# A fused eight-stage transformer kernel: three batches in flight in the first stage, set-up inside it, split value products, and zero products

**Profiler page.** One profiled execution on the slowest core, in us unless ns is written; L12 is line 12 of the kernel. 1 busy time (PEld: TensorE's weight loads), 2 busy tenths in 40 slices (PEclk: granted clock), 3 DMA queues, 4 the chain that ended last, 5 costly groups with the idle time before them and its releaser, 6 DMA issues. The chain is left out here.

```text
span 1698.3 us, 29077 instructions
## 1 busy us (share of the span) xinstructions
PE 1507.7 (89%) x11161; PEld 1279.2 (75%) x11161; DVE 1021.0 (60%) x1500; ACT 706.4 (42%) x1259; POOL 201.1 (12%) x210
## 2 busy tenths in 40 slices
PE   5776769999988979977478999999999999997998
PEld 3454548788867869956367999999998988776997
DVE  4654346777888866635566555655555555336665
ACT  1344115454544444523134444544544444224543
POOL 3231003000069800000000000000000000000000
PEclk9999779999998979987589999999999999998999
DMA  5110134212110033200131010111101120023331
GB/s 170 37 55 19 50 129 135 113 52 106 65 82 2 2 113 108 86 26 1 62 104 43 37 37 37 38 62 47 37 37 47 63 62 1 1 74 120 113 115 54
DMA packets 27777, 107.99 MB, mean 64 GB/s; under 512 B 5670, under 2 KB 7846, under 8 KB 23142
## 3 DMA queue, kind: packets, MB, share of 16 engines
q1 hardware_dynamic: 24486, 98.24, 17.2%
q0 software_dynamic: 2624, 7.77, 1.6%
q10 hardware_dynamic: 560, 0.46, 0.1%
HBM read 106.00 MB, written 0.46 MB: 63 GB/s over the span
## 5 line engine op out<-in xcount | busy, mean ns | idle before, releaser
L1903 PE MATMUL psum<-a_r_hi,a_p_store 125*128 125x256 f32 x1344 | 259.3, 278 | 1.4 <-issue 0.7
L1903 PEld LDWEIGHTS psum<-a_r_hi,a_p_store 125*128 125x128 f32 x1344 | 215.6, 188 | 7.9 <-issue 0.9
L2053 ACT CAST a_p_store<-psum 125x512 fp32r<-125x512 f32 x168 | 98.6, 587 | 284.8 <-PE psum L1919 284.7
L2179 DVE TENSOR_TENSOR a_p_store<-psum,a_p_store 125x512 fp32r<-125x512 f32 x168 | 116.2, 691 | 158.0 <-ACT a_p_store L2053 158.0
L1903 PE MATMUL psum<-a_r_lo,a_p_store 125*128 125x256 f32 x672 | 186.1, 277 | 0.0
L1123 ACT ACTIVATE c_feat<-psum 125x512 f32<-125x512 f32 x192 | 99.2, 603 | 93.1 <-PE psum L1020 90.9
L1256 DVE SCALAR_TENSOR_TENSOR c_w_all<-c_feat,c_mask_now,c_w_all 125x1024 f32<-125x1024 f32 x88 | 119.3, 1355 | 25.8 <-ACT c_feat L1123 22.3
L1880 PE MATMUL psum<-a_t_hi,a_q_hi 128*128 128x500 f32 x336 | 131.2, 446 | 3.0 <-issue 3.0
L1903 PEld LDWEIGHTS psum<-a_r_lo,a_p_store 125*128 125x128 f32 x672 | 126.6, 188 | 6.2
L2157 DVE TENSOR_REDUCE a_neg_max<-psum 128x1 f32<-128x1500 f32 x56 | 96.4, 1721 | 32.6 <-DVE a_inv L2171 19.5
L1880 PE MATMUL psum<-a_t_lo,a_q_hi 128*128 128x500 f32 x336 | 104.3, 392 | 0.0
(11 more groups left out here) (340 smaller groups left out, 3552.3 us busy)
## 6 DMA issues: line engine op xcount, KB each, us to landing
m_w<-in_m_pack SPq DMA_DIRECT2D x64, 448.0 KB, 3.3
c_ctx_t<-in_ctx_t SPq DMA_DIRECT2D x8, 1500.0 KB, 6.9
c_ctx_r<-in_ctx_r SPq DMA_DIRECT2D x8, 1500.0 KB
a_raw<-in_ctx_t SPq DMA_DIRECT2D x8, 1500.0 KB
a_raw<-in_ctx_r SPq DMA_DIRECT2D x8, 1500.0 KB
a_w<-in_a_w SPq DMA_DIRECT2D x32, 256.0 KB, 2.7
w_o<-in_w_o SPq DMA_DIRECT2D x1, 2048.0 KB, 17.8
f_w<-in_f_w SPq DMA_DIRECT2D x2, 1024.0 KB, 5.9
```

The costliest lines, as they stand in the source:

```text
L1903: ins = pe.matmul(ps[:, 7, 0:D], p[:, t, :], v[:, t, :], start=(t == 0 and m == 0), stop=(t == KT - 1 and m == 2))
L2053: act.copy(p_hi[:, 4 * u:4 * u + 4, :].rearrange("p t n -> p (t n)"), ps[0:KP, 6, :]).then_inc(p_hi_ready, 1)
L2179: dve.tensor_tensor(p_lo[:, p4, :].rearrange("p t n -> p (t n)"), ps[0:KP, 6, :], p_hi[:, p4, :].rearrange("p t n -> p (t n)").bitcast(F32 ...
```

**Timings so far.**

| | before |
|---|---|
| median of three runs | 1695.46 us |
| profiled execution, its own time | 1700.07 us |
| its span in the trace | 1698.3 us |
| TensorE busy / VectorE / ScalarE / GpSimd | 1507.7 (89%) / 1021.0 (60%) / 706.4 (42%) / 201.1 us (12%) |
| mean granted TensorE clock | 0.946 |
| first transposes of the first normalisation | at 14.5 us |
| value and output products of the full attention | 1478.7 to about 1529 us |

**Reference program.**

```python
# layer 0 attention: 16 heads, each query sees a window of 9 context rows
x = x + window_attention(layernorm(x), ctx, seg_id, W_kvc, W_dq, W_uq, W_qr, W_uk, W_kr, W_uv, W_o)
x = x + lookup_ffn(layernorm(x), W1, W2)
x = x + memory_attention(layernorm(x), ctx)          # 1500 context rows
x = x + moe_1(layernorm(x), ...)                     # 16 experts
x = x + linear_attention(layernorm(x), ctx, ...)     # feature maps
x = x + fp8_ffn(layernorm(x), ...)                   # weights and rows rounded to fp8
# layer 3 attention: 16 heads of 128, full softmax over 1500 context rows
a = softmax((xn @ Wq) @ (ctx @ Wk).T / sqrt(128)) @ (ctx @ Wv)   # computed as (softmax @ ctx) @ Wv
x = x + a @ Wo
x = x + moe_3(layernorm(x), ...)                     # 8 experts
```

**Patch.** The set-up block is gone: its loads and fills stand in the first stage's streams, in another order of loads. The first stage turns rows three batches ahead, projects two ahead and scores one ahead, and its loops are written out; scores and maxima have two buffers. The output products of the first three pairs stand ahead of the last two batches' turned probabilities. In the full attention the value product is split too: ScalarE and VectorE split the whole weight tile and the head's mixed rows, and TensorE does three products for each. Products of a zero tile (128 x 128 by 128 x 512, bf16), read by nobody, are put at eight places.

```diff
+    def keep_busy(self, pe, n, bank=5):
+        for _ in range(n):
+            pe.matmul(self.psum[:, bank, :], self.idle[:, 0:P], self.idle[:, :], start=True, stop=True)
...
@@ window_attention, TensorE @@
-            def step(i, s, more=True):
-                b, after = 2 * i + s, (i + s, 1 - s)
-                if more:
-                    turn_rows(b + 1, *after)
-                    project(b + 1)
-                turn_probs(b)
-                if more:
-                    turn_keys(b + 1, 1 - s)
-                    score(b + 1, 1 - s)
-                mix(b, s)
...
-            pe.wait_ge(lat_ready, Z + B)
-            pe.wait_ge(comp_ready, 5)
-            for i in range(PAIRS):
+            def output(i):
+                pe.wait_ge(lat_ready, Z + 2 * i + 2)
                 for j in range(HH):
...
+            for b in range(B):
+                score(b + 1)
+                project(b + 2)
+                turn_keys(b + 1)
+                if b >= B - 2:
+                    output(b - (B - 2))
+                if b == B - 1:
+                    output(2)
+                turn_probs(b)
+                turn_rows(b + 3)
+                mix(b)
+            output(3)
...
@@ turn_rows, by table columns @@
-                pe.wait_ge(prob_t_ready, Z + 2 * (b - 1))
-                for c in range(3):
+                if b >= 2:
+                    pe.wait_ge(val_ready, Z + b - 1)
+                for c, done in ((2, 0), (0, 1), (1, 2)):
+                    if done and b >= 3:
+                        pe.wait_ge(prob_t_ready, Z + 2 * (b - 3) + done)
...
@@ ScalarE @@
+            for b in range(B):
+                exps(b)
+                latent_keys(b + 2)
+                values(b + 1)
+                turned_probs(b)
+                turned_rows(b + 3)
@@ VectorE @@
+            for b in range(B):
+                scored(b + 1)
+                normalise(b)
+                rotary_keys(b + 2)
+                turned_table(b + 3)
+                mixed(b)
...
@@ linear_attention @@
+            core.keep_busy(pe, 11)
             core.ln_tensor(pe, k_ln)
...
+            core.keep_busy(pe, 8)
@@ quantised_ffn: before the rows' turns, before the hidden rows' turns, at the end @@
+            core.keep_busy(pe, 24, bank=0)
...
+            core.keep_busy(pe, 22)
...
+            core.keep_busy(pe, 8)
@@ full_attention @@
+            core.keep_busy(pe, 22)
             core.ln_tensor(pe, k_ln)
+            core.keep_busy(pe, 10)
...
-            def value(n, i, s):
-                pe.wait_ge(w_in[s], DMA * (turns + i + 1))
+            def value(n, s):
+                pe.wait_ge(w_lo_ready, Z + H + n + 1)
+                pe.wait_ge(mixed_lo_ready, n + 1)
                 pe.wait_ge(v_lo_ready, Z + n - 1)
                 for c in range(DC):
-                    ins = pe.matmul(packed(ps[:, 2 + s % 2, 0:TOK]), w[:, s, c * P:(c + 1) * P],
-                                    q_all[:, c, :, bass.ds(n * S, S)], start=(c == 0), stop=(c == DC - 1))
+                    for m, (wt, x) in enumerate(split(w_parts, mixed_parts)):
+                        ins = pe.matmul(ps[:, 2 + s % 2, 0:TOK], wt[:, s, c * P:(c + 1) * P], x[:, s % 2, c, :],
+                                        start=(c == 0 and m == 0), stop=(c == DC - 1 and m == 2))
...
+            def split_outputs(n):                       # ScalarE; VectorE subtracts the same two
+                s = n % WS
...
+                act.copy(w_hi[:, s, :], w[:, s, :]).then_inc(w_hi_ready, 1)
+                act.wait_ge(mix_kept, Z + B * RT)
+                act.wait_ge(v_mm, Z + n - 1)
+                act.copy(mixed_hi[:, s % 2, :, :].rearrange("p c (b q) -> p c b q", b=B),
+                         q_all[:, :, :, n * S:(n + 1) * S]).then_inc(mixed_hi_ready, 1)
...
@@ moe, only in moe_1, at the end @@
+            if shared_gate:
+                core.keep_busy(pe, 8)
```

More of the change, by code:

```diff
@@ L318, in window_attention @@
         sem = core.sem
+        x_loaded = sem("w_x_loaded")
+        zeroed = sem("w_zeroed")
+        halves = sem("w_halves")
         idx_in = sem("w_idx_in")
+        down_in = sem("w_down_in")
         fold_in = sem("w_fold_in")
+        absorb_in = sem("w_absorb_in")
         query_in = sem("w_query_in")
@@ L350, in window_attention, with load_rows @@
         block = ctx.enter_context(nc.Block(no_gpsimd_drain=True))
+        def load_rows(eng, k):
+            eng.wait_ge(zeroed, 1)
+            for b in range(k, B, 2):
+                eng.dma_start(core.x_rows[k * SP:k * SP + S, b // 2, :], dram["x"][b]).then_inc(x_loaded, DMA)
         @block.sync
         def _(sp):
+            sp.dma_start(core.ident[:, :], dram["c_ident"]).then_inc(core.const_ready, DMA)
+            load_rows(sp, 1)
+            sp.dma_start(w_kvc_t[:, :], dram["w_kvc_t"]).then_inc(fold_in, DMA)
+            sp.dma_start(w_kr2[:, :], dram["w_kr2"]).then_inc(fold_in, DMA)
+            sp.dma_start(w_dq[:, :, :], dram["w_dq"]).then_inc(down_in, DMA)
+            sp.dma_start(w_key[:, :, 0:KVC], dram["w_kvc"]).then_inc(fold_in, DMA)
+            for dst, src in ((w_qr, "w_qr"), (rope_q, "c_rope_q")):
+                sp.dma_start(dst[:, :, :], dram[src]).then_inc(query_in, DMA)
             for dst, src in ((seg_k, "seg_k"), (win_k, "c_win_k"), (seq_row, "c_seq_row"),
@@ L400, in _ @@
             ins.then_inc(comp_mm, 1)
+            pe.wait_ge(core.const_ready, DMA)
             core.ln_tensor(pe, k_ln)
+            pe.wait_ge(absorb_in, DMA * 2)
+            for h in range(H):
+                ins = pe.matmul(ps[0:QC, 3 + h // 8, (h % 8) * KVC:(h % 8 + 1) * KVC],
+                                w_uq_t[:, h, :], w_uk_t[:, h, :], start=True, stop=True)
+            ins.then_inc(comp_mm, 1)
             pe.wait_ge(core.ln_cols, core.cols_ready(k_ln))
+            pe.wait_ge(down_in, DMA)
             for c in range(DC):
@@ L406, in _ @@
             ins.then_inc(q_mm, 1)
[L407 to L411, removed]
+            pe.wait_ge(query_in, DMA * 2)
             pe.wait_ge(q_abs, 1)
@@ L424, in _, with value_output, turn_rows @@
                 ins.then_inc(q_mm, 1)
-            pe.wait_ge(out_in, DMA * 2)
-            for j in range(HH):
-                if j == 4:
+            def value_output(a):
+                if a:
                     pe.wait_ge(comp_ready, 4)
[L430 to L440, removed]
-                pe.wait_ge(prob_t_ready, Z + 2 * (b - 1))
-                for c in range(3):
+                for j in range(4 * a, 4 * a + 4):
+                    for k in range(2):
+                        ins = pe.matmul(ps[k * KVC:(k + 1) * KVC, 6 + j // 2 % 2, (j % 2) * D:(j % 2 + 1) * D],
+                                        w_uv_t[:, j + k * HH, :], w_o[:, j + k * HH, :], start=True, stop=True)
+                ins.then_inc(comp_mm, 1)
+            def turn_rows(b):
+                if b >= B:
+                    return
+                pe.wait_ge(got_in[b % 2], DMA * GROUPS * (b // 2 + 1))
+                if b >= 2:
[3 more added lines that the diff above has]
+                        pe.wait_ge(prob_t_ready, Z + 2 * (b - 3) + done)
                     for g in range(GROUPS):
-                        ins = pe.transpose(ps[:, c, g * GR:(g + 1) * GR], got[:, s, g, c * P:(c + 1) * P],
+                        ins = pe.transpose(ps[:, c, g * GR:(g + 1) * GR], got[:, b % 2, g, c * P:(c + 1) * P],
                                            core.ident[0:GR, 0:GR])
@@ L457, in project, with turn_keys, score @@
                 ins.then_inc(key_mm, 1)
-            def turn_keys(b, s):
-                pe.wait_ge(key_ready, Z + b + 1)
+            def turn_keys(b):
+                if b >= B:
+                    return
                 for g in range(GROUPS):
-                    ins = pe.transpose(ps[0:GR, 4, g * P:(g + 1) * P], keys[:, s, g * GR:(g + 1) * GR],
+                    ins = pe.transpose(ps[0:GR, 2, g * P:(g + 1) * P], keys[:, b % 2, g * GR:(g + 1) * GR],
                                        core.ident[:, :])
                 ins.then_inc(val_mm, 1)
-            def score(b, s):
+            def score(b):
+                if b >= B:
+                    return
+                pe.wait_ge(key_ready, Z + b + 1)
                 pe.wait_ge(q_staged, Z + b + 1)
@@ L473, in score @@
                         ins = pe.matmul(ps[0:ROW0, 5 + k, g * GR:(g + 1) * GR],
-                                        q_now[:, s, g, k * HH:(k + 1) * HH, :].rearrange("p h q -> p (h q)"),
-                                        keys[:, s, g * GR:(g + 1) * GR], start=True, stop=True)
+                                        q_now[:, b % 2, g, k * HH:(k + 1) * HH, :].rearrange("p h q -> p (h q)"),
+                                        keys[:, b % 2, g * GR:(g + 1) * GR], start=True, stop=True)
                 ins.then_inc(score_mm, 1)
@@ L525, in _ @@
                     ins.then_inc(out_mm, 1)
+            pe.wait_ge(out_in, DMA * 2)
+            value_output(0)
```

(142 more changed lines are left out.)

106 lines of the change are left out of this document (36 added, 70 removed).

**After the run.** The kernel now needs 3.4% less time.

| | before | after |
|---|---|---|
| median of four runs | 1696.58 us | 1637.74 us (1635.67 to 1639.07) |
| ratio, 95% interval | | 0.9656 (0.9638 to 0.9674) |
| profiled span | 1698.3 us | 1635.2 us |
| TensorE busy | 1507.7 us (89%) | 1496.1 us (91%) |
| mean granted clock | 0.946 | 0.970 |

The account below looks back on a forecast made before the run. No one engine was taken to bound the first stage; TensorE was full at full attention's end. Savings of 8 (batches), 9 (output products), 7 (set-up), 2 (full attention) and 7 us (zero products) sum to 33: 1662 us, between 1644 and 1680.

Parts of the forecast that it names:

- the order of the first stage's batches: First stage: with rows turned three batches ahead the keys leave the chain; about 11.5 us a batch, 8 us for eight batches.
- The step that failed: First stage: batches of some 12.5 us would take about 11.5 us, as turned probabilities, turned rows and copies still precede the next exponentials.
- TensorE's 10: First stage: TensorE's busy time in a batch, put at under 10 of some 12.5 us; the batch was expected to stay above it.
- the chain of the 11.5 us: First stage: exponentials, scaling, turned probabilities, turned rows and their copies before the next exponentials, expected to set about 11.5 us a batch.
- The early output products: First stage: output products that ran after the last batch at clock 0.53 mostly move into waits; 9 us saved.
- Set-up and lead-in: First 20 us: loading weights without waiting for the set-up returns 5 us, the second batch's earlier start 2 us.
- The zero products: From 740 to 860 us: a raised clock could return 3 us in each of four stretches, some given back; 7 us counted.
- The full attention's end: Six single-pass products save some 5 us over 16 heads; first head's two splits cost about 2 us, VectorE nears 2.5; 2 us counted.
- The strongest way to a slower kernel: Zero products at half clock delay every stage they precede by 3 us, first-stage batches 1 us slower: 1703 us; slower at 0.03.

**Why the prediction was right in direction and wrong in size.**

The main cause of the outcome is the order of the first stage's batches. With the rest of the change kept and only that order put back to one batch ahead, the kernel took 1666.04 us instead of 1637.74 us: 28.3 us of 58.8 us. In the traces the seven steps from the first to the last scores went from 94.15 to 63.40 us, 30.7 us less. The forecast gave this term 8 us.

**The step that failed** is the sentence that batches took some 12.5 us and would take about 11.5 us, "not TensorE's 10", since turned probabilities, turned rows and their copies still stand in the chain before the next exponentials. Three things in it were off.

First, the start. From the first to the last scores the kernel before took 13.45 us a batch, not 12.5. One turn of its ring, the chain of steps that leads from one batch's scores back to the next batch's (start us, us, engine, line, operation):

```profile
111.69 1.21 DVE L663 SCALAR_TENSOR_TENSOR scores<-psum,mask 112x1008 f32<-112x1008 f32 x1 [4.26 <-PE psum L473]
...
114.87 0.41 ACT L575 ACTIVATE prob<-scores,neg_max 112x126 f32<-112x126 f32 x1
115.17 0.20 ACT L575 ACTIVATION_READ_ACCUMULATOR prob<-scores,neg_max 112x1 f32 x1
115.26 0.40 ACT L575 ACTIVATE prob<-scores,neg_max 112x126 f32<-112x126 f32 x1
...
118.31 1.21 DVE L675 TENSOR_TENSOR prob<-prob,inv 112x1008 f32<-112x1008 f32 x1
...
120.98 0.68 DVE L657 TENSOR_TENSOR keys<-keys,key_sin 64x504 f32<-64x504 f32 x1
...
122.21 1.89 PE L473 MATMUL psum<-keys,q_now 128*112 128x126 f32 x16
...
124.27 1.21 DVE L663 SCALAR_TENSOR_TENSOR scores<-psum,mask 112x1008 f32<-112x1008 f32 x1 [2.60 <-PE psum L473]
```

Scores and maxima 2.4 us, 0.7 us until ScalarE is free, exponentials 3.2 us, scaling 1.5 us, the rest of the keys 2.1 us, turned keys and the score product 2.4 us: 12.6 us with the hops. VectorE finished the keys of batch b+1 only after the scaling of batch b, so keys and score product of the next batch were part of the softmax's ring. The chain has to be read to the point where it closes on itself, with each engine's order of work in it.

Second, the eight exponentials. I had added the reads of the sums to them (4.6 us). The rows start 0.39 us apart, with a read inside each interval: 3.2 us.

Third, what is left. TensorE is nearly full in the changed kernel (timeline rows from one score product to the next, with VectorE's scaling):

```profile
85.06 1.98 PE L476 MATMUL psum<-keys,q_now 128*112 128x126 f32 x16
...
86.88 1.86 PE L451 MATMUL psum<-got_t,w_key 128*128 128x504 f32 x4
...
88.66 1.91 PE L454 MATMUL psum<-got_t,w_key_sw 128*64 128x504 f32 x4
...
89.67 1.78 DVE L704 TENSOR_TENSOR prob<-prob,inv 112x1008 f32<-112x1008 f32 x1
...
90.60 0.57 ACT L579 COPY keys<-psum 64x504 f32<-64x504 f32 x1 [2.23 <-PE psum L454]
...
91.50 0.99 PE L486 MATMUL psum<-ident,prob 112*126 112x112 f32 x8 [0.35 <-DVE prob L704]
...
92.32 1.49 PE L441 MATMUL psum<-ident,got 126*128 126x126 f32 x12
...
94.66 1.98 PE L476 MATMUL psum<-keys,q_now 128*112 128x126 f32 x16
```

It is 9.60 us with 0.35 us of waiting named in it, and ScalarE waits 2.23 us for the key products. With half of the exponentials left out the batch stayed at 9.60 us (one run), so the exponentials, with which the chain of the 11.5 us began, bound nothing. The scaling still does, a little. Two turns later GpSimd's copy of the queries does not stand beside it:

```profile
106.32 0.94 POOL L377 COPY q_now<-q_cat 128x896 f32<-128x896 f32 x1 [6.34 <-PE psum L476]
...
108.88 1.21 DVE L704 TENSOR_TENSOR prob<-prob,inv 112x1008 f32<-112x1008 f32 x1
...
110.21 0.93 PE L486 MATMUL psum<-ident,prob 112*126 112x112 f32 x8
```

The scaling takes 1.21 us instead of 1.78 us, TensorE does not wait for it, and the same products from one score product to the next take 9.04 us (104.27 to 113.31). So TensorE's own sequence is 9.04 us, and the three turns of 9.60 us each hold 0.56 us for a scaling that was slowed. The forecast's "TensorE's 10" was itself high.

The next batch's scores had to leave the ring: with rows and keys as far ahead as in the change, but the scores behind the softmax, the kernel took 1670.01 us. In that kernel the copies of turned rows and the key products got into the ring too, so it doesn't price the scores alone.

**The clock** was left out of that term. In the kernel before the first, third and fifth of the seven turns met the lower of TensorE's two levels behind the wait for the keys. In one of them TensorE had been busy for 0.99 of the 2 us from 105 to 107 us; then (a window, columns length, PE, PEld, DVE, ACT, POOL busy, clock, DMA):

```profile
109.00:111.00 2.00, 2.00 (x12) 2.00 (x11) 0.00 (x0) 0.00 (x0) 0.00 (x0) 0.50 0.00 0
```

The score product took 3.32 us there against 1.89 us, and two such turns 14.46 us against 12.58 us; the first, which had a longer scaling too, took 14.98 us. In the changed kernel 60 to 130 us are at 1.00. Counting seven steps at 12.58 us, about 25 us of the 30.7 us are the shorter ring and 6 us the dips that went with its waits. The Trainium skill (TensorE: Matmul & The Clock Gate, HAM oscillation — how this bites in real kernels) describes a wait in each turn of a kernel that makes TensorE start each turn at half clock. The trace agrees for three of seven turns, with 1.9 us in each of the two where nothing else was longer.

**The early output products** were forecast at 9 us, by the wait they move into and the clock of 0.53 that they left. With all of them put last again the kernel took 7.2 us more, and in the traces the part from the first scores to the stage's end took 8.2 us more, with the clock at 0.56 over 10 us of it. This step held.

**Set-up and lead-in** were forecast at 7 us, and the first scores came 9.2 us earlier in the trace (69.67 to 60.48 us). It was not undone alone. In four other kernels with the same lead-in the first scores came at 56.51 to 59.87 us, so by the traces the term is worth 9 to 13 us and the forecast was 2 to 6 us short of it.

**The zero products** were forecast at 7 us by four stretches at the lower clock. Without them the kernel took 9.1 us more, 7.5 us of it in the fp8 feed-forward, where a stretch with the same 8.02 us of TensorE work in 10 us returned to clock 0.50. Six kernels with the zero products all took 52.1 to 53.7 us for that stage and the two without them 61.1 and 61.2 us. The mechanism held there and the total nearly, but not its spread: the forecast had 3 us in each of four stretches less what is given back, and one stage brought nearly all of it. For the linear attention (39.8 and 40.2 us without, 37.4 to 40.1 us with them) and the start of the full attention (641.4 and 640.7 us to its last turned rows without, 639.8 to 642.8 us with them) no gain is resolved.

**The full attention's end** was forecast at 2 us: 5 us from TensorE, less 2 us for the first head's two splits and something for VectorE. TensorE went from 3.14 to 2.76 us a head (50.2 to 44.1 us over 16 heads), but the change also writes the loop of these heads out: with float32 value products in the written-out loop a head took 2.95 us. So the three products save 0.19 us a head, 3 us and not 5. (The rows gave the float32 value products 27.8 us, 1.74 us a head, where the forecast had 1.55.) Last turned rows to the first value product went from 2.2 to 3.5 us, 1.3 us more. VectorE's new subtraction took 1092 ns on average for 896 columns (busy us, mean ns and idle us behind the bar):

```profile
L2250 DVE TENSOR_TENSOR a_t_lo<-a_q_all,a_t_hi 128x896 fp32r<-128x896 f32 x16 | 17.5, 1092 | 2.1
```

and TensorE was busy for all of 1424 to 1466 us, so VectorE gave nothing back. With float32 put back alone the kernel took 3.1 us more, with overlapping ranges. The traces are sharper: the part from the last turned rows to the stage's end took 53.2 us before, 50.2 us with float32 products in the written-out loop, and 48.3 to 48.7 us in six kernels with the split. The split's own share is 1.5 to 1.9 us, close to the 2 us forecast, though both of its terms came out smaller; the other 3.0 us are the written-out loop (1.3 us) and a stretch at the lower clock at the old loop's start (1.7 us), which the forecast did not have.

The strongest way to a slower kernel, zero products at half clock that delay each stage and a longer ring in the first, didn't come about: the first stage became 47.2 us shorter, and no row of the stage table grew by more than 0.5 us.

**What to carry to other kernels.**

Before a software pipeline is deepened, write down the ring of one turn with each engine's order in it and ask which piece leaves it; here it had to include the next batch's score product and maximum, and turning rows further ahead without that was no gain in the order that was run (1670.01 us). When the ring is broken, the busiest engine's own sequence at full clock is the floor of a turn (9.04 us here), and what is above it (9.60 us) is a wait worth finding. A test that halves the work of another engine on the old ring shows cheaply whether that engine still counts; it says nothing of the engines that it leaves alone. Zero products before short waits are worth trying where a stage of many short waits sits at the lower clock: 7.5 us of one 61 us stage here.

**What the runs showed of the hardware.**

VectorE's scaling of 112 x 1008 probabilities takes 1.21 us alone and can take more when GpSimd copies queries beside it. In the kernel after:

```profile
79.83 0.94 POOL L377 COPY q_now<-q_cat 128x896 f32<-128x896 f32 x1
80.05 1.79 DVE L704 TENSOR_TENSOR prob<-prob,inv 112x1008 f32<-112x1008 f32 x1
```

And in the kernel before:

```profile
75.67 2.49 DVE L675 TENSOR_TENSOR prob<-prob,inv 112x1008 f32<-112x1008 f32 x1
76.15 0.94 POOL L386 COPY q_now<-q_cat 128x896 f32<-128x896 f32 x1
```

By the Trainium skill (SBUF — State Buffer, SBUF: two separate sides) a VectorE operation with two SBUF inputs and a GpSimd operation that reads SBUF exclude each other for a whole instruction. The first pair agrees: 0.58 us more for 0.72 us of overlap. Where the scaling started first by 0.7 to 0.8 us it stayed at 1.21 us and the copy took longer, 1.20 to 1.27 us instead of 0.94 us (four turns of the kernel before, one of the changed kernel). The second pair above doesn't fit, since the scaling had started 0.48 us before the copy and still took 1.28 us longer; GpSimd's spans are rough, so this stays open. The slowed scaling has a price in the changed kernel: the three turns with a scaling of 1.78 or 1.79 us take 9.60 us, and the two turns with the same products and a scaling of 1.21 us take 9.11 and 9.04 us, so it is some 1.5 us in all. An order in which the copy never starts just ahead of the scaling was not run.
